# Six-layer windowed attention on one core: values stationary in the weighting, results feature by row, and rows divided ahead of the transposes

## Chip, core and metric

One NeuronCore of a Trainium2 chip runs the whole program as one launch. The metric is the time of one execution on the device in microseconds (us). Before the change three executions took 2421.08, 2425.31 and 2428.54 us; the median is 2425.31 us.

## What is computed

Four blocks follow one another on float32 data, 4 sequences of 512 tokens with 128 features: a gated convolution with a scan, a routed expert layer, a causal attention with 8 heads, and a stack of six layers. Only the six layers matter here. Cut to what matters, a layer of the reference does this (16 heads of 64, window 32):

```python
x = shift_tokens(x)
q, k, v = split(x @ Wqkv, 3)
q, k = rotary(l2norm(q) * qs), rotary(l2norm(k) * ksc)
bk2, bv2 = look(bk), look(bv)          # 32 keys of this window, 32 of the one before
sim = einsum('bhwie,bhwje->bhwij', bq, bk2) * QK_SCALE
attn = softmax(where(mask, -max, sim), -1)
out = einsum('bhwij,bhwje->bhwie', attn, bv2)
x = x + out.reshape(b, n, INNER) @ Wo
x = x + ffn(shift_tokens(x))           # layer norm, two projections, gelu, one projection
```

## The kernel before

The program has an early part (the first three blocks) and a main part (the six layers). The main part works on tiles of 128 tokens: 6 layers x 4 sequences x 4 tiles = 96 tiles, n = 0 to 95. A batch m is the four tiles of one sequence in one layer.

The main part is a software pipeline whose order is written out by hand. Each engine runs a loop over ticks X, and in each tick it works on several tiles, each at another stage: `at(stage, X - lag, part)` runs one part of a stage for tile X - lag. So each engine's queue is a fixed list, and semaphores alone hold the engines together. The tail of a batch (output projection, second layer norm, feed-forward) is cut into numbered segments, four to a tick; `ending(finish, X, slot)` runs the segments that fall on that slot, counted from FINISH_LAG = 7 ticks after the batch's first tile, at the places in the table AT (L1177).

One tile passes through these stages:

- TensorE projects q and k in four pieces (`project`, L1356) and v in two (`project_v`, L1369), each a 128x512 product into one of three rotating PSUM banks (`ring`).
- ScalarE squares each q and k piece (L1512). VectorE multiplies it by two rotary tables (L1705 into `sinp`, of which there are three buffers, and L1712 into `rot`), and sums the squares (L1716). A chain of eleven small VectorE steps makes the inverse root `rn` of 32 sums; it is fed into the gaps by `fill`, three steps at a time. GpSimd adds `sinp` to `rot` (L1647) and multiplies by `rn` (L1640). TensorE transposes the piece (`rotate`), ScalarE copies it to `qT` or `kT`.
- TensorE makes the scores (`score`) in the PSUM pair `sc`, VectorE takes the maximum (L1685) and subtracts it (L1691), ScalarE takes the exponential (L1540) into `prob`. TensorE transposes `prob` in two halves (`probabilities`), ScalarE copies it to `probT`.
- ScalarE copies v with a column of ones beside each head (65 columns) to `va` (L1518). SyncE stores `va` to `vd` in DRAM (L1309) and loads it back by windows into one of three buffers `vw` (L1321, four transfers); the load waits until the buffer's last tile has been weighted (L1317).
- TensorE weights the values (`weigh`, two halves of 32 products): for head pair j, group a of 32 queries and half h, a 64-row by 32-column block of `probT` is stationary and 65 columns of `vw` stream past it. The result in the PSUM pair `av` has a row per query; its 65th column is the sum of the row's exponentials.
- VectorE takes the reciprocal of that column (L1730) and multiplies (L1736) into `ot`. TensorE transposes `ot` (`out`, L1414, four transposes per half) into the ring, and ScalarE copies that to `oT` (L1556), a row per feature, as the output projection wants it.

A float32 product is two matmul instructions, each with its own weight load (L331); a transpose is one of each (L334). The ring's banks are handed out in the order of RING_TICK (L1171); the users in SLOW share one bank.

## Time and profile before

| | |
|---|---|
| median of three executions | 2425.31 us |
| the profiled execution's own time | 2437.47 us |
| its span, first to last instruction | 2435.6 us |
| busy, of the span: TensorE, VectorE, ScalarE, GpSimd | 87%, 72%, 51%, 46% |
| granted TensorE clock, mean | 0.944 of full speed |

In the rows, PE is TensorE's matmuls, PEld its weight loads, DVE VectorE, ACT ScalarE, POOL GpSimd, and SPq the queue of SyncE, which issues the DMAs. The span counts from the first instruction to the last; the execution's own time is 1.87 us more. Busy time is a union of modelled durations: matmuls overlap each other, so on PE a step's cost is read from one start to the next start and not from its duration.

### The profile page before, as it was taken

How to read it: one execution, taken by the hardware profiler on the slowest of the kernel's cores; microseconds unless marked ns; L12 is line 12 of the kernel's file. 1: busy time of each engine (PE TensorE's matmuls, PEld its weight loads, DVE VectorE, ACT ScalarE, POOL GpSimd, SP SyncE). 2: the span in 40 equal slices, each digit the busy share in tenths (PEclk: the TensorE clock that was granted, in tenths of full speed). 3: DMA queues.
4: the chain of work that ended last, by engine and by line, in shares of the span. 5: the costliest groups of instructions: out<-in, count | busy, mean ns of one | idle time of the engine just before them, and what ended most of it. 6: DMA issues, size and time to landing. Idle time of an engine off the chain costs nothing.

```text
span 2435.6 us, 79075 instructions
## 1 busy us (share of the span) xinstructions
PE 2117.1 (87%) x32888; PEld 1317.9 (54%) x32888; DVE 1764.3 (72%) x4523; ACT 1253.3 (51%) x2343; POOL 1122.6 (46%) x1056
## 2 busy tenths in 40 slices
PE   5556889889589899999999999999999999999986
PEld 2344556556255555555555555555555555555552
DVE  3512555655577798887878889788888888888764
ACT  2232444444255455665555665555656655665553
POOL 2121555555444454545544545545545544554530
PEclk8678899999899999999999999999999999999998
DMA  3054000000534333345334353434343443434321
GB/s 109 4 175 150 5 2 4 5 1 1 161 91 110 90 96 100 93 109 144 100 93 99 94 154 90 110 91 134 100 105 96 110 143 94 101 99 103 94 64 31
DMA packets 112641, 216.50 MB, mean 89 GB/s; under 512 B 12824, under 2 KB 25504, under 8 KB 111136
## 3 DMA queue, kind: packets, MB, share of 16 engines
q1 hardware_dynamic: 111264, 209.36, 31.9%
q8 instruction: 263, 4.31, 0.8%
q0 software_dynamic: 1024, 2.10, 0.3%
q14 instruction: 90, 0.74, 0.1%
HBM read 141.16 MB, written 57.68 MB: 82 GB/s over the span
## 4 chain that ended last, share of the span: by engine, by line
PE 69%; DVE 11%; issue 8%; DMA 5%; ACT 3%; POOL 3%; SPq 1%; ACTq 0%; DVEq 0%; POOLq 0%
PE ring L331 26%; PE ring L334 15%; PE sc L331 11%; PE slow L331 8%; PE av L331 8%; DMA xs<-xT 3%; DVE rot L1712 2%; DVE sinp L1705 1%; POOL prod L971 1%; SPq L1321 1%; ACT sq L1512 1%; DMA vd<-va 1%; DVE n L1716 1%; POOL sorted L1159 1%; POOL yg L790 1%
## 5 line engine op out<-in xcount | busy, mean ns | idle before, releaser
L1640 POOL TENSOR_TENSOR rot<-rot,rn 128x512 f32<-128x512 f32 x384 | 397.9, 1047 | 580.0 <-DVE rn L497 580.0
L331 PE MATMUL ring<-wl,xs 128*128 128x512 f32 x1152 | 619.4, 635 | 29.3 <-DMA xs<-xT 21.4
L1647 POOL TENSOR_TENSOR rot<-rot,sinp 128x512 f32<-128x512 f32 x384 | 490.6, 1278 | 289.7 <-DVE rot L1712 289.7
L1705 DVE TENSOR_TENSOR sinp<-ring,table 128x512 f32<-128x512 f32 x384 | 264.2, 688 | 185.6 <-ACT sq L1512 183.8
L1512 ACT ACTIVATE sq<-ring 128x512 f32<-128x512 f32 x384 | 229.1, 597 | 172.9 <-PE ring L331 170.3
L334 PEld LDWEIGHTS ring<-ident,rot 128*128 128x128 f32 x1536 | 192.6, 144 | 196.3 <-issue 149.2
L1712 DVE TENSOR_TENSOR rot<-ring,table 128x512 f32<-128x512 f32 x384 | 261.1, 680 | 0.0
L1716 DVE TENSOR_REDUCE n<-sq 128x8 f32<-128x512 f32 x384 | 259.4, 676 | 0.0
L334 PE MATMUL ring<-ident,rot 128*128 128x128 f32 x1536 | 231.1, 279 | 18.6 <-DVE rot L1712 11.6
L331 PEld LDWEIGHTS ring<-wl,xs 128*128 128x128 f32 x1152 | 189.6, 198 | 105.1 <-issue 82.9
L1556 ACT ACTIVATE oT<-ring 128x512 f32<-128x512 f32 x192 | 114.4, 597 | 235.3 <-PE ring L334 235.3
L331 PE MATMUL sc<-kT,qT 64*32 64x64 f32 x12288 | 170.1, 224 | 60.8 <-issue 60.7
L1518 ACT ACTIVATE va<-ring 128x512 f32<-128x512 f32 x192 | 115.6, 602 | 202.7 <-PE ring L331 198.4
L331 PEld LDWEIGHTS av<-vw,probT 64*32 64x32 f32 x12288 | 135.4, 106 | 142.4 <-issue 120.2
L331 PEld LDWEIGHTS sc<-kT,qT 64*32 64x32 f32 x12288 | 148.2, 105 | 85.1 <-issue 80.0
L978 POOL TENSOR_SCALAR prob<-prob,soft 128x128 f32<-128x128 f32 (+3 forms) x128 | 139.0, 1091 | 107.8 <-DVE soft L947 107.0
L334 PE MATMUL ring<-ident,prob 128*128 128x128 f32 x1088 | 158.3, 276 | 26.8 <-POOL prob L978 18.8
L331 PE MATMUL slow<-oT,wl 128*128 128x512 f32 x384 | 180.3, 593 | 0.7 <-ACT oT L1556 0.7
L334 PEld LDWEIGHTS ring<-ident,prob 128*128 128x128 f32 x1088 | 128.3, 142 | 86.4 <-issue 43.4
L331 PE MATMUL av<-vw,probT 64*32 64x65 f32 x12288 | 167.6, 226 | 5.2 <-DVE ot L1736 2.7
L1685 DVE TENSOR_REDUCE soft<-sc 128x16 f32<-128x1024 f32 x96 | 117.1, 1220 | 66.4 <-PE sc L331 66.0
L331 PE MATMUL ring<-xn,wl 128*128 128x512 f32 x288 | 141.3, 616 | 14.5 <-DVE rot L1712 12.7
(216 smaller groups left out, 3330.0 us busy)
## 6 DMA issues: line engine op xcount, KB each, us to landing
vw<-vd SPq DMA_DIRECT2D x384, 260.0 KB, 4.4
vd<-va SPq DMA_DIRECT2D x96, 520.0 KB, 2.9
wl<-in_wl SPq DMA_DIRECT2D x6, 2624.0 KB, 12.1
wb<-in_w SPq DMA_DIRECT2D x48, 256.0 KB, 3.3
xs<-xT SPq DMA_DIRECT2D x24, 128.0 KB, 5.4
xf<-xT SPq DMA_DIRECT2D x24, 128.0 KB, 2.2
xs<-xT SPq DMA_DIRECT2D x24, 127.8 KB, 5.5
xf<-xT SPq DMA_DIRECT2D x24, 127.8 KB, 2.3
```

The costliest lines, as they stand in the source:

```text
L331: return e.matmul(out, lhsT, rhs, start=start, stop=stop, skip_group_check=True)
L334: return e.matmul(out, in_, ident[0:in_.shape[0], 0:in_.shape[0]], start=start, stop=stop, is_transpose=True, skip_group_check=True)
L978: e.tensor_scalar(prob2[g % 4][:, 0:n], prob2[g % 4][:, 0:n], soft2[g % 5][:, 3:4], None, ALU.mult).then_inc(S.norm2_pool, 1)
L1512: e.activation(sq[k % 2][:, :, :], src, ACT.Square).then_inc(S.square_act, 1)
L1518: e.activation(va[:, :, 4 * h:4 * h + 4, 0:DL].rearrange("p e j d -> p j e d"), bank_at["v", 2 * n + h][0][:, :].rearrange("p (j e d) -> p ...
L1556: e.activation(oT[m % 2][:, 4 * u:4 * u + 4, t * P:(t + 1) * P], bank_at["out", 2 * n + u][0][:, :].rearrange("p (j t) -> p j t", j=4), AC ...
L1640: e.tensor_tensor(x[:, :, :], x[:, :, :], rn[n % 3][:, PARTS[i] * 8:(PARTS[i] + 1) * 8].unsqueeze(2).to_broadcast([P, 8, DL]), ALU.mult).t ...
L1647: e.tensor_tensor(rot[k % 8][:, :, :], rot[k % 8][:, :, :], sinp[k % 3][:, :, :], ALU.add).then_inc(S.rot_pool, 1)
L1685: e.tensor_reduce(top[:, :], view, AX_X, ALU.max).then_inc(S.dve_step, step.one())
L1705: e.tensor_tensor(sinp[k % 3][:, :, :].rearrange("p h (two d) -> p h two d", two=2), raw.rearrange("p (h two d) -> p h two d", two=2, d=ha ...
L1712: e.tensor_tensor(x[:, :, :], raw.rearrange("p (h d) -> p h d", d=DL), table[:, which, t, :].unsqueeze(1).to_broadcast([P, 8, DL]), ALU.mu ...
L1716: e.tensor_reduce(n2[n % 2][:, PARTS[i] * 8:(PARTS[i] + 1) * 8], sq[k % 2][:, :, :], AX_X, ALU.add).then_inc(S.n2_dve, 1)
```

## The change

The division by the row sums moves ahead of the transposes. VectorE sums the exponentials (`row_sums`) and takes their reciprocals, and GpSimd multiplies `prob` by them (`normed`); the transposes of `prob` wait for that. The column of ones is gone (64 columns of v in place of 65, in `va`, `vd` and `vw`).

`weigh` has its operands exchanged: 64 columns of `vw` (one head) are stationary and 32 columns of `probT` stream past. The result has a row per feature, so the transposes `out` and the multiplication into `ot` are gone, and ScalarE copies straight from `av` to `oT`. The heads lie in `oT` in another order, so the rows of Wo are loaded in that order (`layer_weights`: six transfers for a layer in place of one, four of them in pieces of 512 bytes).

The queues' order is written anew: weighting one tick later (X - 4), FINISH_LAG 8, other places in AT; `w1b` and `last` go to the single bank; four buffers `vw`, two of `sinp`, one of `qkrow`.

```diff
-VW, FILL = 3, 3
+VW, FILL = 4, 3
+        def layer_weights(e, l):
+            w, src, done = wl[l % 2], io["wl"][l], (S.wl_in0, S.wl_in1)[l % 2]
+            e.dma_start(w[:, 0:W_O], src[:, 0:W_O]).then_inc(done, 16)
+            e.dma_start(w[:, W_1:W_ALL], src[:, W_1:W_ALL]).then_inc(done, 16)
+            for h in range(2):
+                for g in range(2):
+                    e.dma_start(w[g * 64:(g + 1) * 64, W_O + h * 4 * D:W_O + (h + 1) * 4 * D]
+                                .rearrange("p (s d) -> p s d", s=4),
+                                src[h * 64:(h + 1) * 64, W_O:W_1].rearrange("p (s g d) -> p g s d", g=2, d=D)[:, g, :, :]
+                                ).then_inc(done, 16)
-        sinp = [sb(f"sinp{i}", [P, 8, DL]) for i in range(3)]
+        sinp = [sb(f"sinp{i}", [P, 8, DL]) for i in range(2)]
-        FINISH_LAG, SCORE_PIECES = 7, 2
+        FINISH_LAG, SCORE_PIECES = 8, 2
-        SLOW = ("wo", "xft", "xnT", "w2")
+        SLOW = ("wo", "xft", "xnT", "w1b", "w2", "last")
-        AT = dict(wo0=3, wo1=6, wo2=7, wo3=10, res=7, xf=7, xft=13, xcp=14, bn0=10, bn1=10, agg=11, nmr=14, app=26, xnT=27,
-                  xnTc=29, w10=29, w11=29, w12=29, gelu=30, w1b0=29, w1b1=29, w1b2=30, hT0=26, hT1=26, hT2=27, w2=33, x=31)
+        AT = dict(wo0=0, wo1=1, wo2=1, wo3=1, res=0, xf=2, xft=6, xcp=7, bn0=11, bn1=15, agg=15, nmr=16, app=22, xnT=24,
+                  xnTc=26, w10=26, w11=27, w12=27, gelu=27, w1b0=26, w1b1=27, w1b2=28, hT0=26, hT1=26, hT2=27, w2=29, x=29, last=34)
...
             def probabilities(n, u):
-                e.wait_ge(S.exp_act, n + 1)
+                e.wait_ge(S.norm_pool, n + 1)
...
             def weigh(n, u):
                 if n or u:
-                    e.wait_ge(S.o_dve, 2 * n + u)
+                    e.wait_ge(S.oT_copied, 2 * n + u)
                 e.wait_ge(S.probT_copied, 2 * n + u + 1)
                 e.wait_ge(vw_in[n % VW], 64 * (n // VW + 1))
-                for j in range(4):
+                for s in range(2 * u, 2 * u + 2):
                     for a in range(PACKS):
-                        for h in range(2):
-                            at = h * 512 + j * (DL + 1)
-                            ins = mm(e, av[a * PACK:(a + 1) * PACK, at:at + DL + 1],
-                                     probT[h * 64:(h + 1) * 64, 4 * u + j, a * PACK:(a + 1) * PACK],
-                                     vw[n % VW][h * 64:(h + 1) * 64, a, 4 * u + j, :])
+                        for g in range(2):
+                            for h in range(2):
+                                at = h * 512 + s * P + a * PACK
+                                ins = mm(e, av[g * 64:(g + 1) * 64, at:at + PACK],
+                                         vw[n % VW][h * 64:(h + 1) * 64, a, 2 * s + g, :],
+                                         probT[h * 64:(h + 1) * 64, 2 * s + g, a * PACK:(a + 1) * PACK])
                 ins.then_inc(S.weigh_mm, 1)
-            def out(n, u):
...
             for X in range(LAST_TICK):
                 ending(finish, X, 0)
+                at(rotate, X - 2, 1)
+                at(project, X - 1, 3)
+                at(probabilities, X - 4, 0)
+                at(rotate, X - 2, 2)
                 ending(finish, X, 1)
+                at(weigh, X - 4, 0)
                 at(rotate, X - 2, 3)
+                at(probabilities, X - 4, 1)
+                at(project, X, 0)
+                at(score, X - 2, 0)
+                at(project, X, 1)
+                at(project_v, X, 0)
+                at(project, X, 2)
+                at(weigh, X - 4, 1)
+                at(score, X - 2, 1)
                 ending(finish, X, 2)
-                at(probabilities, X - 3, 0)
...
+                ending(finish, X, 3)
+                at(project_v, X, 1)
                 at(rotate, X - 1, 0)
...
             def copy_out(n, u):
-                e.wait_ge(S.oT_mm, 2 * n + u + 1)
+                e.wait_ge(S.weigh_mm, 2 * n + u + 1)
...
+            def normed(n, _):
+                p = prob[n % 2][:, :, :, :].rearrange("p j e k -> p (j e) k")
+                e.wait_ge(S.inv_dve, n + 1)
+                e.tensor_tensor(p, p, inv[n % 2][:, :].unsqueeze(2).to_broadcast([P, HEADS, KEYS]),
+                                ALU.mult).then_inc(S.norm_pool, 1)
...
             for X in range(LAST_TICK):
+                at(unit, X - 2, 2)
+                at(rotated, X - 1, 1)
+                at(unit, X - 2, 3)
+                at(rotated, X - 1, 2)
+                at(unit, X - 1, 0)
+                at(rotated, X - 1, 3)
                 at(rotated, X, 0)
-                at(unit, X - 1, 2)
...
+                at(unit, X - 1, 1)
+                at(normed, X - 3, 0)
...
                 e.wait_ge(S.square_act, k + 1)
-                if k >= 3:
-                    e.wait_ge(S.rot_pool, k - 2)
+                if k >= 2:
+                    e.wait_ge(S.rot_pool, k - 1)
...
-            def divide(n, u):
...
+            def row_sums(n, _):
+                e.wait_ge(S.exp_act, n + 1)
+                e.tensor_reduce(sums[:, :], prob[n % 2][:, :, :, :].rearrange("p j e k -> p (j e) k"), AX_X,
+                                ALU.add).then_inc(S.dve_step, step.one())
...
+                e.reciprocal(inv[n % 2][:, :], sums[:, :]).then_inc(S.inv_dve, 1)
...
                 ending(finish, X, 0)
                 fill()
-                at(soften, X - 2, 0)
                 at(products, X, 0)
-                at(divide, X - 3, 0)
                 at(products, X, 1)
-                at(products, X, 2)
-                at(products, X, 3)
                 ending(finish, X, 1)
                 fill()
-                at(divide, X - 3, 1)
+                at(products, X, 2)
                 ending(finish, X, 2)
                 fill()
+                at(soften, X - 2, 0)
                 ending(finish, X, 3)
                 fill()
+                at(products, X, 3)
+                at(row_sums, X - 2, 0)
```

## Rows read from the trace of the kernel before

**Rows 1.** The page: span, busy time by engine, chain that ended last by engine

```profile
span 2435.6 us, 79075 instructions
...
PE 2117.1 (87%) x32888; PEld 1317.9 (54%) x32888; DVE 1764.3 (72%) x4523; ACT 1253.3 (51%) x2343; POOL 1122.6 (46%) x1056
...
PE 69%; DVE 11%; issue 8%; DMA 5%; ACT 3%; POOL 3%; SPq 1%; ACTq 0%; DVEq 0%; POOLq 0%
```

**Rows 2.** Busy time by stretch, 740 to 2340 us, with granted clock and DMA share

```profile
740.00:2340.00 1600.00, 1506.05 (x28178) 909.80 (x28178) 1348.01 (x3132) 934.03 (x1561) 803.79 (x711) 0.98 0.40 105
```

**Rows 3.** The exponential's line: ns min/median/max, first and last start

```profile
L1540 ACT ACTIVATE prob<-prob x96: 1047/1049/1057, 659.5 to 2366.1; 128x1024 f32<-128x1024 f32 x96
```

**Rows 4.** Waits of PE and DVE, 740 to 2340: us in total, times, longest

```profile
PE sc L331 <- issue: 53.7, 27, 3.8
PE ring L331 <- DVE rot L1712: 12.7, 21, 0.6
PE ring L331 <- DMA xs<-xT: 11.5, 12, 1.6
...
DVE sinp L1705 <- ACT sq L1512: 156.7, 153, 3.5
DVE soft L1685 <- PE sc L331: 55.5, 37, 4.0
```

**Rows 5.** PE in order of time in one tick: start, us, engine, line, op

```profile
1642.05 0.66 PE L334 MATMUL ring<-ident,ot 128*128 128x128 f32 x4
1642.64 0.86 PE L331 MATMUL sc<-kT,qT 64*32 64x64 f32 x64
1643.42 0.66 PE L334 MATMUL ring<-ident,ot 128*128 128x128 f32 x4
1643.92 1.02 PE L331 MATMUL ring<-wl,xs 128*128 128x512 f32 x2
...
1646.17 0.86 PE L331 MATMUL av<-vw,probT 64*32 64x65 f32 x64
1646.96 1.98 PE L331 MATMUL ring<-wl,xs 128*128 128x512 f32 x4
```

**Rows 6.** Eight matmuls with 128-column loads and eight streamed columns, early part

```profile
48.35 0.95 PE L331 MATMUL sc<-rw,x1T 128*128 128x8 f32 x8
48.35 0.86 PEld L331 LDWEIGHTS sc<-rw,x1T 128*128 128x128 f32 x7 [0.24 <-issue]
```

**Rows 7.** Busy time and counts for `av` alone, first 0.10 us of a half

```profile
1646.16:1646.26 0.10, 0.09 (x10) 0.09 (x18) 0.00 (x0) 0.00 (x0) 1.00 0.65 184
```

**Rows 8.** PE in order of time around one stop in the scores

```profile
2288.41 0.45 PE L331 MATMUL sc<-kT,qT 64*32 64x64 f32 x31
2290.74 0.46 PE L331 MATMUL sc<-kT,qT 64*32 64x64 f32 x33 [1.88 <-issue]
...
2291.71 1.91 PE L331 MATMUL ring<-wl,xs 128*128 128x512 f32 x2
```

**Rows 9.** Groups of instructions, 740 to 2340: count, busy us, mean ns, idle before

```profile
L1647 POOL TENSOR_TENSOR rot<-rot,sinp 128x512 f32<-128x512 f32 x356 | 455.1, 1278 | 259.8 <-DVE rot L1712 259.8
L1640 POOL TENSOR_TENSOR rot<-rot,rn 128x512 f32<-128x512 f32 x355 | 367.9, 1047 | 536.2 <-DVE rn L497 536.2
...
L1712 DVE TENSOR_TENSOR rot<-ring,table 128x512 f32<-128x512 f32 x355 | 241.4, 680 | 0.0
...
L1736 DVE TENSOR_TENSOR ot<-av,over 128x512 f32<-128x512 f32 x177 | 121.5, 687 | 3.0
...
L1685 DVE TENSOR_REDUCE soft<-sc 128x16 f32<-128x1024 f32 x89 | 108.5, 1219 | 55.8 <-PE sc L331 55.5
...
L1556 ACT ACTIVATE oT<-ring 128x512 f32<-128x512 f32 x177 | 105.7, 597 | 216.9 <-PE ring L334 216.9
...
L1730 DVE RECIPROCAL over<-av 128x8 f32<-128x8 f32 x177 | 35.1, 198 | 0.0
```

**Rows 10.** Issue of a layer's weights on SyncE's queue: ns min/median/max

```profile
L1250 SPq DMA_DIRECT2D wl<-in_wl x5: 365/531/1126, 621.8 to 1977.1; - x5
```

More of the change, by code:

```diff
@@ L212, in build @@
             band32 = eb("band32", [P, 2, GROUP, KEYS])
+            causal = eb("causal", [P, P], BF16)
             causal32 = eb("causal32", [P, P])
@@ L277, in build @@
         table = sb("table", [P, 4, TILES, DL])
-        qkrow = [sb(f"qkrow{i}", [P, 4, DL]) for i in range(2)]
+        qkrow = sb("qkrow0", [P, 4, DL])
         xs = [sb(f"xs{i}", [P, TOKENS]) for i in range(2)]
@@ L287, in build @@
         kT = sb("kT", [P, PAIRS, WINDOW + TOKENS])
-        va = sb("va", [P, 2, PAIRS, DL + 1])
-        vw = [sb(f"vw{i}", [P, PACKS, PAIRS, DL + 1]) for i in range(VW)]
+        va = sb("va", [P, 2, PAIRS, DL])
+        vw = [sb(f"vw{i}", [P, PACKS, PAIRS, DL]) for i in range(VW)]
         soft = [sb(f"soft{i}", [P, HEADS]) for i in range(2)]
-        over = [sb(f"over{i}", [P, 2, 4]) for i in range(2)]
+        sums = sb("sums", [P, HEADS])
+        inv = [sb(f"inv{i}", [P, HEADS]) for i in range(2)]
         prob = [sb(f"prob{i}", [P, PAIRS, 2, KEYS]) for i in range(2)]
         probT = sb("probT", [P, PAIRS, P])
-        ot = sb("ot", [P, HEADS, DL])
         oT = [sb(f"oT{i}", [P, PAIRS, TOKENS]) for i in range(2)]
@@ L1193, in ending @@
             m, seg = divmod(4 * (X - FINISH_LAG) + slot, 16)
-            for back in (3, 2, 1, 0):
+            for back in (4, 3, 2, 1, 0):
                 if 0 <= m - back < BATCHES:
@@ L1214, in steps @@
                     use("w2", m)
-                if seg == AT["x"] + 5 and m >= LAST:
+                if seg == AT["last"] and m >= LAST:
                     use("last", m - LAST)
@@ L1231, in bank_freed @@
             return {"qk": (S.cos_dve, n + 1), "v": (S.v_copied, n + 1), "w1": (S.gelu_act, n + 1),
-                    "out": (S.oT_copied, n + 1), "rot": (S.qkT_copied, n + 1), "prob": (S.probT_copied, n + 1),
+                    "rot": (S.qkT_copied, n + 1), "prob": (S.probT_copied, n + 1),
                     "wo": (S.res_main, n + 1), "xft": (S.xf_copied, n + 1), "xnT": (S.xnT_copied, n + 1),
@@ L1283, in finish @@
                     layer(l + 2)
-                if seg == AT["x"] + 18 and l == DEPTH - 1:
+                if seg == AT["last"] + 13 and l == DEPTH - 1:
                     e.wait_ge(S.out_act, b + 1)
@@ L1473, in finish @@
                     ins.then_inc(S.w2_mm, 1)
-                if seg == AT["x"] + 5 and l == DEPTH - 1:
+                if seg == AT["last"] and l == DEPTH - 1:
                     e.wait_ge(S.sum_dve, b + 1)
@@ L1590, in finish @@
                                      bias=col[:, at:at + 1]).then_inc(S.gelu_act, 1)
-                if seg == AT["x"] + 5 and l == DEPTH - 1:
+                if seg == AT["last"] and l == DEPTH - 1:
                     e.wait_ge(S.last_mm, b + 1)
@@ L1596, in finish @@
                                  ACT.Copy).then_inc(S.last_copied, 1)
-                if seg == AT["x"] + 17 and l == DEPTH - 1:
+                if seg == AT["last"] + 12 and l == DEPTH - 1:
                     e.wait_ge(S.shift_fin, b + 1)
@@ L1804, in finish @@
                     chains.append(norms["out"])
-                if seg == AT["x"] + 13 and l == DEPTH - 1:
+                if seg == AT["last"] + 8 and l == DEPTH - 1:
                     while norms["out"] in chains:
```

126 lines of the change are left out of this document (43 added, 83 removed).

## Prediction

> **What bounds the kernel now.** The page comes first [rows 1]: TensorE is busy 87% of the span, VectorE 72%, and the chain that ended last runs through TensorE for 69%. Shares over the whole span mix the early part with the layers, so the next view is busy time by stretch [rows 2]: from 740 to 2340 us, where the pipeline is full, TensorE is busy 1506 of 1600 us (94%), VectorE 84%, ScalarE 58%, GpSimd 50%. The exponential runs once per tile, so its line gives the pace [rows 3]: from 659.5 to 2366.1 us in 95 steps, 17.96 us per tile; the stretch holds 89 tiles. Per tile TensorE is thus busy 16.9 us and idle 1.05 us; VectorE is busy 15.1 us and idle 2.8. The waits say what the idle time is [rows 4]. TensorE waits 53.7 us in the scores for nothing that the profile shows, 11.5 us for the shifted x, 12.7 us for banks that VectorE frees. VectorE waits 156.7 us for squares and 55.5 us for scores, both fed by TensorE. So TensorE's queue sets the pace, and work taken out of it is worth its time as long as VectorE, at 15.1 of 17.96 us, can follow.
>
> **The transposes of the result go.** In one tick the two halves of `out` start at 1642.05 and 1643.42, and what follows them at 1642.64 and 1643.92 [rows 5]: 0.59 + 0.50 = 1.09 us per tile. Times 96: 105 us off TensorE's queue. ScalarE's copies from the ring (597 ns each, 192 of them [rows 9]) become copies from `av` of the same 512 columns: 0, beside TensorE.
>
> **The weighting with exchanged operands** is the uncertain term. A half now takes 0.79 us, 1646.17 to 1646.96 [rows 5]: 64 matmuls of 65 columns on eight 64x32 blocks of the array. The new half has as many instructions, but 32 columns stream on four blocks of 64x64 (32/4 against 65/8: the same streaming), and each weight load has 64 columns where it had 32. What a load costs where nothing covers it is read from the early part [rows 6]: with only eight columns streaming, seven loads of 128 columns take 0.86 us in all, 0.19 of that the last one's own duration, so one starts every (0.86 - 0.19)/6 = 0.112 us. In proportion, 32 columns take 28 ns and 64 take 56. If the four blocks load side by side, a matmul comes every 56/4 = 14 ns, and a half takes 64 x 14 ns = 0.90 us plus some 0.16 us of first load and last drain: 1.06 us. That is 0.27 more per half, 0.54 per tile, 52 us in 96 tiles. The low bound is 0: with the same count of instructions and the same streaming nothing gets shorter. The high bound is loading side by side in the two column halves only: 64 x 56/2 = 1.79 + 0.16 = 1.95 us, 1.16 more per half, 223 us in all. I take 52, because in the first 0.10 us of a half 18 loads and 10 matmuls begin [rows 7]; at 28 ns each, four strips of columns loading one block at a time would have begun at most four each, 16, so some blocks above one another were loading together.
>
> The Trainium skill, page "TensorE: Matmul & The Clock Gate", section "Part 3: Packing small matmuls — row/col tiling", says that a weight load overlaps running matmuls only where the row group differs. By that rule a row half would load and stream in turn, and the new half would take about 32 x (56 + 28) ns = 2.7 us; today's half, 32 x (28 + 56) ns, would take just as long, and it takes 0.79 us, so the trace contradicts it for blocks of different columns, and it gets no chance of its own.
>
> **Stops in the scores.** At 2288.41 TensorE runs 31 of the second 64 score matmuls and stops for 1.88 us, though the second half waits for no semaphore (the waits of `score` stand in its first piece) [rows 8]; "issue" names no engine, and I read it as the queue's own supply of instructions running out where hundreds are issued in 3 us. There are 27 such waits [rows 4]. After one, two matmul instructions took 1.91 us against 1.02 [rows 5, 8]: the clock was low, and over the stretch it was 0.98 [rows 2]. Now the dense pieces lie close together: scores, transposes, scores. After the change they are spread: half a weighting; scores between projections; then half a weighting and half the scores in a row. Bounds: -54 us of waits and some -25 of clock (2% of 1600 us lost at half rate is 32 us at most) if all vanish; +20 if the new pair, 256 instructions in a row, is worse. I take half, -25 for the stops and -10 for the clock.
>
> **The wait for shifted x** (11.5 us [rows 4]) comes from SyncE's order: the transfer is queued behind the loads of `vw`, which wait for a weighting late in the tick. With four buffers they wait for an older one. But the stores of v now follow a v projection at the tick's end. I take -8, between -12 and +10.
>
> **Row sums and division.** VectorE loses two reciprocals and two products, 2 x (198 + 687) = 1.77 us per tile, and gains a sum over 1024 columns, by its twin the maximum 1.22 us, and a reciprocal, 0.20 [rows 9]: -0.35 us, to 14.8. GpSimd gains a product of 1024 columns: twice L1640's 1.05 us, 2.1, at most twice L1647's, 2.6 [rows 9]. It has 9.3 us per tile (4 x 2.33) and goes to 11.4. Both lie beside TensorE: 0, as long as the tick is longer than these loads. Behind the product on GpSimd's queue stand the next tile's two last pieces, then TensorE's rotations of them. The new wait, transposes of `prob` for `normed`, has most of a tick of room, because weighting was moved one tick back and `vw` got its fourth buffer for it.
>
> **The new order.** A batch's tail, 4.1 us of TensorE per tile on average (16 wo, 12 feed-forward and 6 w2 matmul instructions of 0.45 us [rows 5], and eight transposes, over four tiles), moves to other ticks: by AT all of wo, 7 us, now falls in one tick of four, and one tick has only 0.5 us. There TensorE's tick is about 16.9 - 1.1 + 0.5 - 4.1 + 0.5 = 12.7 us, and neither GpSimd's 11.4 us nor VectorE's loop of waits shrinks with it; with `sinp` down to two buffers, VectorE also waits for GpSimd's sum of the piece before last. I charge 20 us, 0.8 us in each of 24 light ticks; between 0 and 60. The ring has fewer users (12.75 per tick against 15.5): of the 12.7 us of waits for banks [rows 4] I take -8, between -12.7 and 0.
>
> **Small ones.** Five more issues per layer of weights, 0.53 us each [rows 10], 16 us on SyncE in all, in slack of a whole tick: 0; without it, 3 us per layer. One `qkrow` buffer, the moved tile `causal`, the missing memset, 1.5% fewer bytes of v: 0. At the end, where nothing overlaps, the last tile pays sum, reciprocal and product (3.5 us) for 0.9 of division and 1.1 of transposes; with one more stage at the start: +5.
>
> **Sum.** -105 (transposes) + 52 (weighting) - 35 (stops and clock) - 8 (shifted x) - 8 (banks) + 0 (row sums, division) + 20 (order) + 5 (ends) = -79 us. The profiled execution's own time is 2437.47 us, 1.87 above its span and 12 above the median; so 2358 for it, and **2346 us** against the median of 2425.31.
>
> **Rivals.** *VectorE and GpSimd set the pace:* the loop square, products, inverse root, GpSimd, rotation keeps its 2.8 us of idle per tile, and a tile takes 14.8 + 2.8 = 17.6 us. Gain 0.35 x 96 = 34 us: 2391. For it: two `sinp` buffers and GpSimd's longer queue. Against: VectorE's waits are for TensorE's results [rows 4].
>
> *Slower: only column halves load side by side.* The weighting then costs 223 us; with -105 and +5, and every stop gone because nothing is dense any more (-54): +69, 2494. It decides from the point where the added half costs over 0.55 us, half of 1.09. For it: 16 and 18 loads [rows 7] lie close. Against: the same count.
>
> *No change:* loads at some 1.5 us per half, or waits of the new order, eat what the transposes gave: 2425.
>
> *More:* the loads stay hidden and all stops vanish: -105 - 54 - 25 + 5 = -179, 2246.
>
> **How the numbers follow.** Forecast 0.58 (2300 to 2380), VectorE and GpSimd 0.19, slower 0.13, no change 0.06, more 0.04. A measurement of this kernel tells 0.3%, 7 us, from no change. Faster is forecast, first rival and more: 0.81; same 0.06; slower 0.13. The range leaves out the slower case and the best of the last one: 2280 to 2430.
>
> **What would show it.** Right: no group `ot` on PE or DVE; a half of the weighting 1.0 to 1.1 us from start to start; the exponential's pace near 17.1 us; waits on "issue" before scores under 30 us; GpSimd's product near 2.1 us; PE still over 92% busy in the full stretch. Wrong: a half of 1.5 us or more; PE waiting for `prob` or `rot` from GpSimd, or VectorE's `sinp` for L1647's successor, by more than 1 us per tile; new "issue" waits where weighting and scores meet.

## The result, and the profile after

The changed kernel takes **2336.32 us** (median of four executions, 2334.78 to 2337.17) against 2424.9 us for the kernel before, measured beside it: a ratio of 0.964, 95% interval 0.9612 to 0.9669. The prediction was 2346 us within 2280 to 2430. The profiled execution took 2334.78 us, with a span of 2332.9.

The page of the changed kernel: span, busy time by engine, and the chain that ended last.

```profile
span 2332.9 us, 77184 instructions
...
PE 2052.1 (88%) x32120; PEld 1285.8 (55%) x32120; DVE 1710.3 (73%) x4331; ACT 1238.5 (53%) x2343; POOL 1294.5 (55%) x1151
...
PE 56%; DVE 18%; issue 8%; POOL 8%; ACT 4%; DMA 4%; SPq 1%; DVEq 0%; ACTq 0%; POOLq 0%
```

Against [rows 1], TensorE has 65 us less to do and fills one per cent more of a shorter span. GpSimd has gained 172 us of work, and the chain now runs through VectorE for 18% (11% before) and through GpSimd for 8% (3%): TensorE is less alone in setting the end.

Busy time by stretch of the changed kernel, in the columns of [rows 2]:

```profile
740.00:2250.00 1510.00, 1450.43 (x27627) 886.34 (x27632) 1291.37 (x2947) 923.14 (x1565) 961.06 (x798) 1.00 0.41 110
```

Its exponential's line, as in [rows 3]:

```profile
L1540 ACT ACTIVATE prob<-prob x96: 1048/1068/1073, 656.8 to 2255.6; 128x1024 f32<-128x1024 f32 x96
```

The pace is (2255.6 - 656.8)/95 = 16.83 us per tile, 17.96 before. The stretch holds 1510/16.83 = 89.7 tiles, about as many as the 89 of [rows 2], so the two can be laid side by side: TensorE was busy for 1506 us and idle for 94; now it is busy for 1450 and idle for 60. The granted clock went from 0.98 to 1.00.

The ends are as the two lines give them: the first exponential starts 2.7 us sooner, and from the last one to the end of the span it is 77.3 us where it was 69.5. That is +5.1 us; the steps between, 95 x 1.13 = 108 us. Sum: -103, the difference of the two spans. (The medians differ by 89; the profiled execution of the kernel before lay 12 us above its median.)

The changed kernel's waits of TensorE in that stretch (us, times, longest):

```profile
PE av L343 <- issue: 21.5, 54, 1.0
PE sc L343 <- issue: 19.2, 29, 1.5
PE ring L343 <- DMA xs<-xT: 7.8, 6, 1.8
PE ring L343 <- DVE rot L1718: 4.9, 12, 0.5
PE ring L346 <- DVE rot L1718: 1.8, 5, 0.6
...
```

Beside [rows 4], the kernel before has one more line of waits for VectorE's banks, at the transposes:

```profile
PE ring L334 <- DVE rot L1712: 10.0, 6, 4.0
```

The 53.7 us of stops in the scores [rows 4] have become 19.2. Of the 21.5 us in the weighting only 5.7 (10 waits) fall inside a half; the other 15.8 (44 waits) stand ahead of a half's first product and are waits for `probT`, as shown below. So the stops are some 29 us shorter. The waits for shifted x fell by 3.7 us, those for VectorE's banks by 16 (12.7 + 10.0 before, 4.9 + 1.8 now).

The same view for VectorE:

```profile
DVE sinp L1711 <- ACT sq L1512: 63.0, 83, 4.5
DVE sinp L1711 <- POOL rot L1652: 46.1, 85, 0.8
DVE hT L1786 <- PE slow L343: 35.9, 26, 1.8
DVE sums L1733 <- ACT prob L1540: 19.0, 22, 2.2
...
DVE soft L1691 <- PE sc L343: 5.3, 4, 3.2
```

The first line was 156.7 us and the last 55.5 [rows 4]. The second is new: with two `sinp` buffers VectorE waits for GpSimd's sum of the piece before last, 0.5 us at a time. That is the mark of the first rival, and it is small. The third, for TensorE's feed-forward products, is new too.

The order of TensorE in one tick of the changed kernel:

```profile
1643.61 1.14 PE L343 MATMUL av<-probT,vw 64*64 64x32 f32 x64
1644.68 0.86 PE L343 MATMUL sc<-kT,qT 64*32 64x64 f32 x64
...
1650.38 1.14 PE L343 MATMUL av<-probT,vw 64*64 64x32 f32 x64 [0.35 <-issue]
1651.44 0.66 PE L346 MATMUL ring<-ident,rot 128*128 128x128 f32 x4
```

A half of the weighting takes 1.07 and 1.06 us from start to start; it was 0.79 [rows 5], and 1.06 was predicted. The 0.35 us ahead of the later one, which is the first half of the next tile, carry the name "issue" too, but the order of ScalarE shows the copy that this half needs ending at 1650.27, 0.1 us before it starts, so this is a wait for `probT`. Of the 44 waits ahead of a first half 41 look just like it: 0.35 us, with the copy ending 0.10 us before the start.

```profile
1649.68 0.59 ACT L1546 ACTIVATE probT<-ring 128x512 f32<-128x512 f32 x1
```

Groups of the changed kernel, in the columns of [rows 9]:

```profile
L1646 POOL TENSOR_TENSOR prob<-prob,inv 128x1024 f32<-128x1024 f32 x89 | 169.5, 1905 | 0.0
...
L1733 DVE TENSOR_REDUCE sums<-prob 128x16 f32<-128x1024 f32 x89 | 108.0, 1214 | 19.0 <-ACT prob L1540 19.0
...
L1555 ACT ACTIVATE oT<-av 128x512 f32<-128x512 f32 x179 | 106.4, 595 | 49.7 <-PE av L343 49.7
```

The division on GpSimd takes 1.905 us (2.1 was estimated), the row sums 1.214 (1.22), ScalarE's copies out of `av` 595 ns where those out of the ring took 597. No group reads or writes `ot` any more.

**TensorE's time by kind.** For the table each matmul instruction of the trace is charged the time up to the start of the next one; what passes after its own end, if it is over 0.05 us, is idle. It covers the 84 tiles from the first weighting of tile 4 to that of tile 88, in us per tile.

| kernel | weighting | transposes of the result | idle | all else | tile |
|---|---|---|---|---|---|
| before | 1.60 | 1.14 | 1.04 | 14.24 | 18.02 |
| changed | 2.17 | 0 | 0.66 | 14.20 | 17.04 |

So -1.14 + 0.58 - 0.38 - 0.04 = -0.98 us per tile.

### The profile page after: what moved, and what is told of

It reads as the page before. It is cut to its first block, busy times and chain, and to the rows that moved or that the text cites. A ratio compares the mean times of both kernels' runs of the same rounds, so it can differ in the third digit from the quotient of the medians.

```text
span 2332.9 us, 77184 instructions
## 1 busy us (share of the span) xinstructions
PE 2052.1 (88%) x32120; PEld 1285.8 (55%) x32120; DVE 1710.3 (73%) x4331; ACT 1238.5 (53%) x2343; POOL 1294.5 (55%) x1151
## 4 chain that ended last, share of the span: by engine, by line
PE 56%; DVE 18%; issue 8%; POOL 8%; ACT 4%; DMA 4%; SPq 1%; DVEq 0%; ACTq 0%; POOLq 0%
PE ring L343 20%; PE sc L343 10%; PE ring L346 8%; PE av L343 8%; PE slow L343 8%; POOL rot L1652 2%; DVE sums L1733 2%; DVE rot L1718 2%; DMA xs<-xT 2%; POOL rot L1639 2%; DVE n L1722 1%; DVE sinp L1711 1%; DMA vd<-va 1%; POOL prod L983 1%; PE slow L346 1%
## 5 line engine op out<-in xcount | busy, mean ns | idle before, releaser
L343 PE MATMUL ring<-wl,xs 128*128 128x512 f32 x1152 | 593.0, 619 | 38.9 <-DMA xs<-xT 19.5
L1652 POOL TENSOR_TENSOR rot<-rot,sinp 128x512 f32<-128x512 f32 x384 | 485.5, 1273 | 29.8 <-DVE rot L1718 29.3
L343 PEld LDWEIGHTS av<-probT,vw 64*64 64x64 f32 x12288 | 200.2, 135 | 141.5 <-issue 139.1
L343 PE MATMUL av<-probT,vw 64*64 64x32 f32 x12288 | 221.2, 220 | 25.1 <-issue 23.3
L346 PEld LDWEIGHTS ring<-ident,rot 128*128 128x128 f32 x1536 | 179.1, 141 | 85.1 <-issue 65.7
L1535 ACT ACTIVATE qT<-ring 128x512 f32<-128x512 f32 x192 | 115.3, 601 | 168.1 <-PE ring L346 168.0
L346 PE MATMUL ring<-ident,prob 128*128 128x128 f32 x1088 | 174.4, 277 | 20.2 <-POOL prob L990 20.1
L1646 POOL TENSOR_TENSOR prob<-prob,inv 128x1024 f32<-128x1024 f32 x96 | 182.9, 1905 | 9.1 <-DVE inv L1740 9.1
L343 PE MATMUL slow<-oT,wl 128*128 128x512 f32 x384 | 172.7, 593 | 0.8 <-ACT oT L1555 0.8
L1555 ACT ACTIVATE oT<-av 128x512 f32<-128x512 f32 x192 | 114.1, 594 | 56.4 <-PE av L343 56.4
```

Source lines behind the costliest of these rows:

```text
L343: return e.matmul(out, lhsT, rhs, start=start, stop=stop, skip_group_check=True)
L346: return e.matmul(out, in_, ident[0:in_.shape[0], 0:in_.shape[0]], start=start, stop=stop, is_transpose=True, skip_group_check=True)
L1535: e.activation(dst, src, ACT.Copy).then_inc(S.qkT_copied, 1)
L1646: e.tensor_tensor(p, p, inv[n % 2][:, :].unsqueeze(2).to_broadcast([P, HEADS, KEYS]), ALU.mult).then_inc(S.norm_pool, 1)
L1652: e.tensor_tensor(rot[k % 8][:, :, :], rot[k % 8][:, :, :], sinp[k % 2][:, :, :], ALU.add).then_inc(S.rot_pool, 1)
```

## Experiments

The kernel under test is the changed one unless another is named. Rows of waits and of busy time are of the stretch from 740 to 2250 us. All ratios are to the kernel before, run on the same chip; the changed kernel itself stands at 0.964 (0.9612 to 0.9669). 0.001 is 2.4 us.

### The transposes put back

```diff
             def weigh(n, u):
...
                 e.wait_ge(vw_in[n % VW], 64 * (n // VW + 1))
+                for j in range(4):
+                    at = (j // 2) * 512 + (2 * u + j % 2) * P
+                    turn(e, av[:, at:at + P], probT[:, 4 * u + j, :])
```

> The changed kernel with eight transposes per tile put back on TensorE, four ahead of each half of the weighting, into the columns of av that the half then writes over; nobody waits for them and no other engine has more to do. Theory (TensorE's queue sets the pace): four cost 0.43 to 0.55 us per half, 0.86 to 1.09 us per tile, so 80 to 105 us more than the changed kernel's 2336, 2416 to 2441 us. Rival (VectorE and GpSimd set the pace now): part of it falls into TensorE's waits, under 40 us more, below 2376 us.

2387.91 us, ratio 0.9863 (0.9817 to 0.9909): 0.0223 above the changed kernel, 54 us, between the two expectations. Its order of TensorE, one line of its waits, and its busy time by stretch:

```profile
1648.32 0.60 PE L346 MATMUL av<-ident,probT 128*128 128x128 f32 x4
1648.85 1.14 PE L343 MATMUL av<-probT,vw 64*64 64x32 f32 x64
...
```

```profile
PE av L346 <- issue: 15.7, 45, 0.3
```

```profile
740.00:2250.00 1510.00, 1479.34 (x27654) 946.33 (x27652) 1259.42 (x2887) 898.12 (x1526) 937.27 (x779) 1.00 0.41 108
```

Four transposes take 0.53 us from start to start, 1.06 per tile, 102 us in 96 tiles. About half is paid. By the accounting of the table the transposes cost 1.08 us per tile, and 0.67 come back: 0.33 of idle time, 0.22 of the projections of q, k and v (5.66 to 5.44), 0.12 elsewhere. Of the projections' matmuls in the stretch, 39% take over 0.5 us from start to start in the changed kernel (mostly 0.53, where the median is 0.43), with the transposes put back 24%; that 0.1 us is close to a 128-column load that nothing covers (0.112, [rows 6]). Why more loads show in one kernel than in the other was not tested. What the run shows is that TensorE's queue held some 0.6 us of slack per tile, which added work fills first. The wait for `probT` is still there, 15.7 us in the line above: it now stands ahead of the added transposes, the first to read `probT`.

With 0.58 us per tile more in its weighting than the kernel before and 0.06 less in its transposes, this kernel is still 33 us faster than the one before (0.0137 x 2424.9). The new order and stages, all that is changed but those two, are worth at least that.

### Half of the features left out of the weighting

```diff
+                                c = DL // 2 if n else DL
-                                ins = mm(e, av[g * 64:(g + 1) * 64, at:at + PACK],
-                                         vw[n % VW][h * 64:(h + 1) * 64, a, 2 * s + g, :],
+                                ins = mm(e, av[g * 64:g * 64 + c, at:at + PACK],
+                                         vw[n % VW][h * 64:(h + 1) * 64, a, 2 * s + g, 0:c],
```

> From the second tile on each weight load of the weighting has 32 columns in place of 64, on the same four blocks, so half of the features of every result are left out; the number of instructions and the streamed columns stay. Theory (the loads of 64 columns bind the half, 56 ns on each of four blocks): a half falls from 1.07 us back to about 0.79 us, 0.54 us per tile, so 2336 - 52 = 2284 us. Rival (the half is bound by the stream or by the instructions): no change, 1.07 us and 2336 us.

2319.71 us, 0.9593 (0.9551 to 0.9636): 11 us below the changed kernel by the ratios, whose intervals overlap, and 17 by the medians. Its order of TensorE:

```profile
1656.87 0.76 PE L343 MATMUL av<-probT,vw 64*32 64x32 f32 x64
1657.56 0.66 PE L346 MATMUL ring<-ident,rot 128*128 128x128 f32 x4
```

A half takes 0.69 us, 0.38 less, so the loads do set its length: 64 x (56 - 28)/4 ns would have been 0.45 less. (The same sum gives 0.61 us for a half, and 0.69 was measured; what holds the shorter half was not looked for.) But of 2 x 0.38 x 96 = 73 us only 11 to 17 arrive, or 31 by the accounting of the table (0.32 us per tile; the profiled execution took 2310.56 us, 9 below the median). Its waits of TensorE and of VectorE say where the rest is:

```profile
PE sc L343 <- issue: 29.2, 33, 1.8
...
PE ring L343 <- DVE rot L1719: 18.1, 49, 0.6
PE ring L346 <- DVE rot L1719: 17.9, 30, 1.1
```

```profile
DVE sinp L1712 <- POOL rot L1653: 59.1, 103, 2.4
```

TensorE comes sooner and finds banks that VectorE has not freed: 36 us in these lines, 6.7 in the changed kernel. The stops in the scores grew too, by 10 us. Its idle time per tile went from 0.66 to 1.14 us.

### Twice the columns streamed

```diff
+                                c = 2 * PACK if a < PACKS - 1 else PACK
-                                ins = mm(e, av[g * 64:(g + 1) * 64, at:at + PACK],
+                                ins = mm(e, av[g * 64:(g + 1) * 64, at:at + c],
...
-                                         probT[h * 64:(h + 1) * 64, 2 * s + g, a * PACK:(a + 1) * PACK])
+                                         probT[h * 64:(h + 1) * 64, 2 * s + g, a * PACK:a * PACK + c])
```

> In three of four products of the weighting 64 columns stream in place of 32 (the upper 32 are written over by the next product), 56 columns on average; loads and instructions stay. Theory (loads bind, and the stream runs beside them): 56 columns in two passes take 47 ns on a block, below the 56 ns of a load, so a half stays at 1.07 us (up to 1.15) and the time at 2336 us (up to 2350). Rival (load and stream follow one another on a block, or the stream binds): 20 ns more per matmul on each of four blocks, 64 x 20 / 4 = 0.32 us more per half, 60 us more, 2396 us.

2334.26 us, 0.9644 (0.9602 to 0.9687): no change. Its order of TensorE:

```profile
1643.06 1.13 PE L343 MATMUL av<-probT,vw 64*64 64x64 f32 x64
1644.13 0.86 PE L343 MATMUL sc<-kT,qT 64*32 64x64 f32 x64
```

With 64 columns streaming instead of 32 in three of four groups a half still takes 1.07 us. The stream, up to 64 columns, runs wholly beside the loads. Together with the run before, this settles the term of the weighting: its price is that of the 64-column loads.

### The scores next to the weighting

Score 0 moves from between two projections to right behind weighting 1, so that 64 weightings and 128 scores stand in one row.

```diff
-                at(score, X - 2, 0)
                 at(project, X, 1)
                 at(project_v, X, 0)
                 at(project, X, 2)
                 at(weigh, X - 4, 1)
+                at(score, X - 2, 0)
                 at(score, X - 2, 1)
```

> The first half of the scores moves from between two projections to just behind the second half of the weighting, so that 128 + 144 + 128 instructions of short matmuls follow one another; the same work, and the scores end at the same place. Theory (the stops come from TensorE's supply of instructions where over 256 are used up in about 3 us): the stops come back, 2 to 3 us each with the clock's loss, in at least every second tile: 60 to 150 us more, 2396 to 2486 us, with waits on issue in sc of 60 us and more. Rival (the stops of before were something else): within 10 us of 2336 us.

2443.08 us, 1.0107 (1.0061 to 1.0153): 113 us above the changed kernel, for the same instructions. Its order of TensorE and its waits:

```profile
1650.25 1.14 PE L343 MATMUL av<-probT,vw 64*64 64x32 f32 x64
1651.31 0.41 PE L343 MATMUL sc<-band,identb 64*32 64x512 bf16 x8
1651.54 0.80 PE L343 MATMUL sc<-kT,qT 64*32 64x64 f32 x60
1653.30 0.88 PE L343 MATMUL sc<-kT,qT 64*32 64x64 f32 x68 [0.96 <-issue]
```

```profile
PE sc L343 <- issue: 63.1, 60, 2.9
PE ring L343 <- DVE rot L1718: 30.4, 43, 0.9
PE ring L343 <- ACT probT L1546: 26.3, 83, 0.3
```

TensorE stops 60 matmuls into the scores, which wait for no engine there. By the accounting of the table its idle time grows by 1.08 us per tile (0.66 to 1.74), and no other kind of work changes by more than 0.12. The lines name 96 us of it: 44 are added stops, and 26 + 26 are banks of the ring that now come late, presumably because the projections that stood behind score 0 follow one another without it. So close packing does cause stops, but they are less than half of this kernel's loss.

The trace also shows what these stops wait for. The page counts the packets of a DMA queue that brings instructions:

```profile
q8 instruction: 256, 4.19, 0.7%
```

That is 16,384 bytes each, and one packet for some 256 of TensorE's 65660 records (matmuls, weight loads, semaphores); the transposes put back, 1536 instructions more, made it 262 packets. From 740 us on, all 60 stops inside the scores of this kernel lie a whole number of times 251.7 records apart (to within 5), and each ends 1.2 to 1.6 us after such a packet has landed. The same holds for the 39 stops inside scores and weightings of the changed kernel (251.5 records) and for the 30 of the kernel before (250.9). From the start of a packet to TensorE going on it takes 2.1 to 3.3 us, while 256 instructions of these short matmuls and their loads are used up in some 1.6 to 2.1 us (two halves of 0.79 or 1.07). So the stops are waits for the next portion of instructions, as the prediction had read them.

### One head of sixteen divided

```diff
-                e.tensor_tensor(p, p, inv[n % 2][:, :].unsqueeze(2).to_broadcast([P, HEADS, KEYS]),
+                e.tensor_tensor(p[:, 0:1, :], p[:, 0:1, :],
+                                inv[n % 2][:, 0:1].unsqueeze(2).to_broadcast([P, 1, KEYS]),
```

> GpSimd divides one head of sixteen in place of all (15/16 of the division is left out), so its 1.9 us per tile falls to some 0.2; all waits and the order stay. Theory (the division lies beside TensorE, but GpSimd's sums of the rotary products come later for it, and VectorE waited 46 us for them): 15 to 45 us less than 2336, most of VectorE's waits for GpSimd gone. Rival (the division is wholly hidden): within 10 us of 2336.

2339.05 us, 0.9651 (0.9635 to 0.9668): no change. Its busy time by stretch:

```profile
740.00:2250.00 1510.00, 1449.06 (x27791) 888.76 (x27793) 1276.90 (x2960) 923.96 (x1568) 817.83 (x799) 1.00 0.41 110
```

GpSimd has 143 us less to do in the stretch, and nothing follows from it. The division is hidden, as the prediction had it; the theory recorded for this run was wrong.

### The kernel before, its dense part taken apart

From the kernel before; of its tick only score 1 is moved:

```diff
                 at(score, X - 2, 0)
                 at(out, X - 4, 0)
-                at(score, X - 2, 1)
                 at(out, X - 4, 1)
                 at(project_v, X, 0)
+                at(score, X - 2, 1)
```

> The kernel before with one move in TensorE's list: the second half of the scores goes behind the second half of the result's transposes and the first v projection, so the scores' halves no longer lie close together. Theory (stops from the supply of instructions were a cost of the old order, and about 56 us of waits and 20 us of clock went with it): waits on issue fall under 20 us, the time falls by 40 to 75 us from 2425. Rival (the old order's stops were filled by later waits, VectorE's above all, which gets its scores 1 us later): within 15 us of 2425, or slower.

2425.1 us, 1.000 (0.9989 to 1.0012): no change, measured over ten executions. Its waits of TensorE and of VectorE:

```profile
PE ring L331 <- DMA xs<-xT: 22.9, 16, 2.6
PE ring L331 <- DVE rot L1712: 20.8, 52, 0.6
...
PE sc L331 <- issue: 1.3, 3, 0.6
```

```profile
DVE soft L1685 <- PE sc L331: 156.3, 78, 6.0
```

The stops of [rows 4] (53.7 us in 1600, this stretch has 1510) are gone, and TensorE waits for shifted x and for banks instead. TensorE's idle time per tile fell by 0.14 us alone (1.04 to 0.90). VectorE waits longer for the later scores (156.3 us, 55.5 in [rows 4]), so the run changes two things, and what the stops alone were worth is not separated.

### The kernel before, three of four transposes left out

From the kernel before: from the second tile on, only one of four transposes of the result is made, and three quarters of it are stale.

```diff
-                for j in range(4):
+                for j in range(1 if n else 4):
```

> The kernel before, from the second tile on, with one of the four transposes of each half of the result (the other three are left out, so three quarters of the result are stale); every wait and the order stay. Six transposes of 0.107 us less on TensorE per tile are 62 us in 96 tiles. Theory (TensorE's queue set the pace of the old order, so the transposes alone were worth their time): 45 to 62 us less than 2425. Rival (as with the stops, which the old order filled with other waits when they went): under 20 us less.

2401.1 us, 0.9895 (0.9833 to 0.9957): 25 us below the kernel before. By the accounting of the table these transposes took 1.14 us per tile and now take 0.46; the idle time grew from 1.04 to 1.17, the projections from 5.67 to 5.78, and the tile is 0.39 us shorter, not 0.68. So in the old order, too, work taken out is worth only part of its time: some 25 of 0.68 x 96 = 65 us (10 to 40 by the interval).

### The weighting moved

Weighting 0 goes behind the last rotation, weighting 1 between two projections.

```diff
-                at(weigh, X - 4, 0)
                 at(rotate, X - 2, 3)
+                at(weigh, X - 4, 0)
                 at(probabilities, X - 4, 1)
...
                 at(project, X, 1)
+                at(weigh, X - 4, 1)
                 at(project_v, X, 0)
                 at(project, X, 2)
-                at(weigh, X - 4, 1)
```

> The changed kernel with two moves in TensorE's list: the first half of the weighting goes behind the rotation that followed it (its probT is copied by then), and the second half goes between the second and third projection, away from the scores. Theory (40 us of waits on issue are half a wait for that copy, half the supply of instructions): both shrink to under 15 us together, and the time falls by 10 to 25 us from 2336. Rival (VectorE and GpSimd fill the gap): within 7 us of 2336.

2452.28 us, 1.0104 (1.0059 to 1.015): 112 us above the changed kernel. One line of its waits of TensorE, and its order:

```profile
PE ring L346 <- DVE rot L1718: 59.3, 43, 2.0
```

```profile
1655.85 0.66 PE L346 MATMUL ring<-ident,rot 128*128 128x128 f32 x4 [1.14 <-DVE rot L1718]
1656.43 1.14 PE L343 MATMUL av<-probT,vw 64*64 64x32 f32 x64
...
1661.00 1.14 PE L343 MATMUL av<-probT,vw 64*64 64x32 f32 x64
1663.37 1.02 PE L343 MATMUL ring<-wl,xs 128*128 128x512 f32 x2 [1.23 <-issue]
```

The last rotation needs a bank that VectorE's product frees, and weighting 0 had covered that wait: 59.3 us of such waits in the stretch, 1.8 in the changed kernel. And weightings and scores now lie within 5 us of one another, with a stop behind them. The waits for `probT` did go: none of this kernel's "issue" waits in the weighting stands ahead of a half's first product.

### A more even tail

In the table AT, the projection `wo` is spread over two ticks:

```diff
-        AT = dict(wo0=0, wo1=1, wo2=1, wo3=1, res=0, xf=2, xft=6, xcp=7, bn0=11, bn1=15, agg=15, nmr=16, app=22, xnT=24,
+        AT = dict(wo0=0, wo1=1, wo2=4, wo3=5, res=4, xf=6, xft=10, xcp=11, bn0=15, bn1=19, agg=19, nmr=20, app=22, xnT=24,
...
-                  ... x=29, last=34)
+                  ... x=29, last=38)
```

> The changed kernel with the output projection of a batch cut over two ticks in place of one (places of wo, res, xf, xft, xcp, bn, agg, nmr and last in AT); the same work. Theory (ticks with little of the tail on TensorE are bound by VectorE and GpSimd, ticks with much of it by TensorE, so the unevenness costs): the time falls by 20 to 45 us from 2336, and ticks between the exponentials spread less than 14.2 to 20.9 us. Rival (TensorE's sum alone counts): within 10 us of 2336.

2519.65 us, 1.0397 (1.0375 to 1.0418): 184 us above the changed kernel. Its waits of TensorE:

```profile
PE ring L343 <- DMA xs<-xT: 58.7, 16, 5.4
...
```

The chain from the residual to the next layer's x became longer, and the next layer's first tiles wait for it, up to 5.4 us at a time. The ticks did not become more even either: from weighting to weighting the four of a batch last 21.1, 14.1, 24.3 and 15.8 us. The edit lengthens a dependency as well as evening out the ticks, so what unevenness costs is not answered by it.

### Shorter row sums, alone and with the shorter weighting

From the second tile on, sums over one head of sixteen (then also with the halved weighting of above):

```diff
-                e.tensor_reduce(sums[:, :], prob[n % 2][:, :, :, :].rearrange("p j e k -> p (j e) k"), AX_X,
+                c = 1 if n else HEADS
+                e.tensor_reduce(sums[:, 0:c], prob[n % 2][:, :, :, :].rearrange("p j e k -> p (j e) k")[:, 0:c, :], AX_X,
```

> The changed kernel with the row sums taken over one head of sixteen from the second tile on (the other sums keep the first tile's values, so the division is mostly left out in effect), 1.1 us per tile less on VectorE; all waits stay. Theory (VectorE has come level with TensorE, in the ticks with little of the tail above all): 20 to 50 us less than 2336. Rival (TensorE alone still sets the pace): within 10 us of 2336.

> Half weight loads and short row sums together (both leave out what they left out alone): 0.76 us per tile less on TensorE and 1.1 us less on VectorE. Theory (both engines now bind in turn, so that half loads alone gave back some 20 of 73 us): together they give clearly more than the sum of the two alone, 60 to 90 us less than 2336. Rival (the halves' time was simply not on the path, or another loop binds): no more than the two alone, about 20 to 40 us less.

Alone: 2327.62 us, 0.9603 (0.9543 to 0.9663), not to be told from the changed kernel. Both: 2287.55 us, 0.9421 (0.9357 to 0.9484), 53 us below it. By the ratios the pair gains more than its two halves (0.0219 against 0.0047 + 0.0037), as if TensorE and VectorE bound in turn; in the accounting of the table it does not (0.48 us per tile against 0.32 + 0.18). The intervals are as wide as the difference, so this is not settled. The waits of TensorE with both shortened show what takes turns:

```profile
PE sc L343 <- issue: 39.7, 48, 2.3
PE av L343 <- issue: 33.7, 61, 1.8
...
PE ring L346 <- DVE rot L1719: 1.8, 5, 0.9
```

With the sums short, the waits for VectorE's banks are gone (36.0 us to 1.8), but the waits under "issue" grow from 50.2 to 73.4, and TensorE's idle time stays at 1.06 us per tile (1.14).

### Four steps of the small chain per gap

```diff
-VW, FILL = 4, 3
+VW, FILL = 4, 4
```

> The changed kernel with four steps of the inverse roots' chain in every gap of VectorE in place of three; the same work. Theory (the late inverse root holds GpSimd, whose sums VectorE waits for, 46 us): GpSimd starts earlier in a tick and the time falls by 5 to 25 us from 2336. Rival (the steps only move, and what stands behind them is late): within 7 us, or slower.

2352.86 us, 0.971 (0.9649 to 0.9771): not faster; 0.007 above the changed kernel, at the edge of what the intervals tell. The theory fell, though the wait that it named became shorter:

```profile
DVE sinp L1711 <- POOL rot L1652: 31.4, 51, 0.7
```

It was 46.1 us, and the time did not follow.

A third `sinp` buffer was not tried, so what the loss of it costs stays open; the 46 us of VectorE's waits for GpSimd are the most that these rows show for it. No run beat the changed kernel with the whole computation in it.

## Why the prediction was right, and where it was not

Forecast and result agree: 2346 against 2336 us. The table of the first section, times 96, set against the terms of the sum:

| term | predicted us | measured us |
|---|---|---|
| transposes of the result | -105 | -109 |
| weighting | +52 | +55 |
| idle: stops -25, shifted x -8, banks -8, order +20 | -21 | -36 |
| clock | -10 | -18 |
| all else of TensorE's work | 0 | +14 |
| row sums, division | 0 | 0 |
| ends | +5 | +5 |
| sum | -79 | -89 |

The measured column is of the two profiled executions, whose spans differ by 103 us; that its sum is also the difference of the medians is chance.

- **Weighting: right, with its mechanism.** The estimate from the 128-column loads of [rows 6] gave 1.06 us per half; 1.06 to 1.07 was measured. Less to load made it shorter, more to stream did not make it longer. The bound of 1.95 us, and with it the slower rival, fell. The Trainium skill, page "TensorE: Matmul & The Clock Gate", section "Part 3: Packing small matmuls — row/col tiling", says that a weight load overlaps running matmuls only where the row group differs; a sentence above it in that section also allows a load into a background weight buffer. By the first rule alone a half would have been 2.7 us, so this trace does not bear it out for blocks of different columns in the new shape either.
- **Row sums and division at 0: right.** With 15/16 of the division's elements taken away the time stays; with 15/16 of the row sums' it fell by 9 us, within the intervals. The cover named for it, most of a tick of room, holds.
- **Stops, -25: right in size and in cause.** Inside scores and weightings 53.7 + 2.1 us became 19.2 + 5.7, 31 us less, and every one of these waits ends shortly after a portion of instructions has landed. Packed closer, they grew by 44 us. That they are worth their time was not shown: with nearly all of them gone from the old order the time was the same, in a run that also brought VectorE its scores later.
- **Order, +20: the step that failed, with luck in its number.** It charged GpSimd and VectorE, which could not follow a light tick of 12.7 us of TensorE's work. From weighting to weighting the four ticks of a batch last 13.7, 14.7, 20.7 and 19.2 us, and TensorE is idle for 1.0, 1.1, 0.6 and 0.0 us of them. The lightest tick does hold 12.7 us of work, but none of its idle time is a wait for VectorE or GpSimd: 0.57 us are under "issue" and 0.37 are shifted x. In the next one 0.18 of 1.1 are VectorE's banks. What the order did add is the wait for ScalarE's copy of `probT`, 15.8 us, 43 of its 44 times in the two light ticks, where none of the tail's work stands between the transposes and the weighting. The sum had no such wait; that it comes near 20 us is luck. The new wait for GpSimd's `sinp` lies beside TensorE: when it fell from 46.1 to 31.4 us the time did not.
- **Banks, -8, shifted x, -8, and clock, -10: right in direction.** The waits for shifted x fell by 3.7 us. Those for VectorE's banks fell by 16: 7.8 in the line that the sum had, 8.2 at the transposes, which it had left out. TensorE was at its lower clock (0.5 of full speed) for 48 us of the 84 tiles before and for 7 us after. The matmuls outside the weighting and the result's transposes that began there took 18 us longer than their kind at full clock, and 2.4 us after the change; that is -18 us in 96 tiles. The rest of TensorE's work grew by 14 us, which no term foresaw and no run explains.
- **Ends, +5: luck in its parts.** The end became 7.8 us longer and the start 2.7 us shorter; the sum had put 1.5 us at the end and the rest at the start.
- **"Work taken out of it is worth its time": too simple, though the sum came out.** Three runs priced it: 54 of 102 us for the transposes put back, some 25 of 65 for those left out of the old kernel, 11 to 31 of 73 for a shorter weighting. What TensorE no longer does it waits for in part: for VectorE's banks, for instructions, for shifted x. In the change itself the whole difference arrived, because the new order took 0.38 us of idle time per tile away in the same step, where work taken out alone adds idle time (0.13 us per tile in the old order, 0.48 in the new). That the change is worth what its parts sum to is thus a result of both halves, work and order. By name the waits of TensorE fell by 31 us of stops, 16 of banks and 3.7 of shifted x, against 15.8 new ones for `probT`; which step of the new order brought each was not separated.
- **The first rival, VectorE and GpSimd set the pace,** is true in part: waits for VectorE's banks are some of the missing halves, but when they were taken away too, waits on issue took their place. VectorE's idle time did not stay at 2.8 us per tile, as the rival supposed, but fell to (1510 - 1291)/89.7 = 2.4.

The steps between tiles 4 and 88 account for 83 us of the 108 that the pace gave. Of the other 25, 9 lie in the first four steps and 15 in the last seven; at 0.98 us per tile they would be 11, and what the last 14 come from was not traced.

## What to carry to other kernels

Where short matmuls run on four 64x64 blocks of the array, price them by the columns of their weight loads divided by the blocks that load side by side, and only then by what streams. For eight 64x32 blocks that price does not hold: the same sum gives 0.38 us for the old half, and 0.79 was measured. Work taken from an engine that is busy 94% of the time is worth its time only as far as the others follow: ask what it will wait for instead, and count on a part (a sixth to a half in three runs here) unless the order is made anew with it. In an order written out by hand, look at what a piece covers (a bank on its way, a row of short instructions broken up) before moving it; of four moves in the order here one changed nothing, three cost 112 to 184 us.

## What was not expected of the hardware

- **On four blocks the weight loads alone set the length.** 64 matmuls with 64-column loads take 1.06 to 1.07 us whether 32 or 64 columns stream; with 32-column loads 0.69 us.
- **A queue of short matmuls runs out of instructions.** After 64 weightings and some 60 scores TensorE stood still for 0.96 us with no engine to wait for; the longest such wait was 2.9 us. In the three kernels counted the stops come only at every 251st or 252nd of its recorded instructions, each ending 1.2 to 1.6 us after a 16,384-byte packet of the instruction queue has landed. Longer instructions in between make them rarer: 60 stops in the scores in the packed order, 29 in the changed kernel, 3 in the old order taken apart.
- **"Issue" is not always that.** The 0.35 us ahead of a weighting were put down to it, though the copy of its operand had ended only 0.1 us before the weighting began; 44 of the 54 waits of that line were of this kind. A wait on several semaphores should be checked against the engines named in the code.
